# Router logits by a held weight and four column tiles in a fused transformer, mixture and scan kernel

### What does this kernel compute?

```python
# end of layer 0
x = x + s * g
xn = _layernorm(x, axis=-1)                       # eps 1e-5
# start of layer 1's mixture; its input is that xn, T = 2048 tokens of H = 128
xf = xn.reshape(T, H)
xr = xf * rsqrt(mean(xf * xf, axis=-1, keepdims=True) + 1.19e-7)
logits = xr @ router_w.T                          # 8 experts
probs = softmax(logits); topk_p, topk_i = top_k(probs, 2)
...
shared = silu(x @ sg) * (x @ su) @ sd
```

### Which lines change?

- Router logits: the 8-column router weight, padded with zeros to 32 columns, is held as the stationary operand and 512 tokens at a time stream past it; the four token parts go to four column tiles of the array. The result has experts on partitions, is copied to SBUF by ScalarE, and is turned by four transposes that stand behind the first slice of the shared expert.
- The router weight, the `below` matrix and the shared expert's three weights are loaded in stage 3. They lie in the space of `dtr_even`, a tile of the scan, whose first load now waits for the end of the shared expert.
- The mean square of `XN` is no longer summed in stage 4. It is worked out on POOL in stage 3 from the variance of `X` and the norm's scale: four small steps for part 0, four for part 1, four for parts 2 and 3 together, set between the steps that the norm needs.

```diff
@@ stage 3, POOL
                         link = Chain(pool, s_pch)
+                        link(nc.gpsimd.memset(w_r, 0.0))
                         link(nc.gpsimd.memset(neghalf[:, :], -0.5))
+
+                        def root_of_x(b, n=1):
+                            c = slice(4 * b, 4 * (b + n))
+                            link(nc.gpsimd.tensor_tensor(rn_x[:, c], rstw[:, c], rstw[:, c], ALU.mult))
+                            link(nc.gpsimd.tensor_tensor(rn_x[:, c], rn_x[:, c], mw[:, c, 1], ALU.mult))
+                            link(nc.gpsimd.tensor_scalar(rn_x[:, c], rn_x[:, c], 1.1920929e-07, None, ALU.add))
+                            link(nc.gpsimd.tensor_tensor(rn_x[:, c], rn_x[:, c], neghalf[:, 0:4 * n], ALU.pow))
...
                         for b in range(B):
                             scale_and_offset(b, mw, rstw, ofw, 1)
+                            if b in (1, 2):
+                                root_of_x(b - 1)
+                        root_of_x(2, 2)
@@ stage 3, SyncE (new)
+                        sp.wait_ge(s_pch, 1)
+                        for dst, src in ((w_r[:, 0:NE], A["w_router"]), (below, A["below"])):
+                            sp.dma_start(dst, src).then_inc(s_wr, 16)
+                        for dst, src in ((w_sg, A["w_sg"]), (w_su, A["w_su"]), (w_sd, A["w_sd"])):
+                            sp.dma_start(dst, src).then_inc(s_w4, 16)
@@ stage 4, SyncE
-                    for dst, src in ((w_r[:, :], A["w_router"]), (below[:, :], A["below"])):
-                        sp.dma_start(dst, src).then_inc(s_wr, 16)
-                    for dst, src in ((w_sg[:, :], A["w_sg"]), (w_su[:, :], A["w_su"]), (w_sd[:, :, :], A["w_sd"])):
-                        sp.dma_start(dst, src).then_inc(s_w4, 16)
...
+                    sp.wait_ge(s_od, at(3, 1, 1))
                     sp.wait_ge(s_dt, 2)
                     sp.dma_start(dt_dram[0].rearrange("(h p) t -> p h t", p=P), dt[:, :, :]).then_inc(s_dst0, 16)
@@ stage 4, POOL
-                    pool.wait_ge(s_ms4, 1)
-                    link(nc.gpsimd.tensor_scalar(cols[:, 0, :], cols[:, 0, :], 1.0 / D, 1.1920929e-07, ALU.mult, ALU.add))
-                    nc.gpsimd.tensor_tensor(cols[:, 0, :], cols[:, 0, :], neghalf[:, :], ALU.pow).then_inc(s_rn4, 1)
@@ stage 4, TensorE
-                    for t in range(NT):
-                        last = mm(r_bank[:, NE * t:NE * t + NE], XT[:, t // 4, P * (t % 4):P * (t % 4) + P], w_r[:, :], start=True, stop=True)
+                    for c in range(4):
+                        last = mm(r_bank[32 * c:32 * c + 32, :], w_r, XT[:, c, :], start=True, stop=True, tile_position=(0, 32 * c), skip_group_check=True)
                     last.then_inc(s_lg4, 1)
+
+                    def turn_logits():
+                        pe.wait_ge(s_lgk, 1)
+                        for t in range(4):
+                            last = nc.tensor.transpose(x_bank[:, P * t:P * t + P], lgT[:, P * t:P * t + P], ident[:, :])
+                        last.then_inc(s_lg4, 1)
...
                         shared(0, (f,))
+                        if f == 0:
+                            turn_logits()
@@ stage 4, ScalarE
+                    act.wait_ge(s_lg4, 1)
+                    nc.scalar.activation(lgT[:, :], r_bank[:, :], ACT.Copy).then_inc(s_lgk, 1)
@@ stage 4, VectorE
-                    TT(sq[:, :, :], XN[:, :, :], XN[:, :, :], ALU.mult).then_inc(s_sq4, 1)
-                    dve.wait_ge(s_sq4, 1)
-                    nc.vector.tensor_reduce(cols[:, 0, :], sq[:, :, :], AX.X, ALU.add).then_inc(s_ms4, 1)
...
-                    dve.wait_ge(s_rn4, 1)
-                    dve.wait_ge(s_lg4, 1)
-                    link(TT(pr[:, :, :], r_bank[:, 0:NT * NE].rearrange("p (t e) -> p t e", e=NE), wide(cols[:, 0, :]), ALU.mult))
+                    dve.wait_ge(s_lg4, 2)
+                    by_chunk = lambda a: a.rearrange("p (c t) e -> p t c e", t=4)
+                    link(TT(by_chunk(pr[:, :, :]), x_bank[:, :].rearrange("p (t c e) -> p t c e", t=4, c=4)[:, :, :, 0:NE], by_chunk(wide(rn_x[:, :])), ALU.mult))
```

More of the change, by code:

```diff
@@ L68, in build_stages @@
         tap_dram = nc.dram_tensor("taps_of_layers", [3, P, 4, 256], fp32).ap()
+        s_wr, s_w4 = (keep.enter_context(nc.semaphore(name)) for name in ("router_loaded", "shared_loaded"))
         keepx = ExitStack()
         X = sb(keepx, "X", [P, NT, D])
+        rn_x = sb(keepx, "rn_x", [P, NT])
         XR = sb(keepx, "XR", [P, NT, D + 2])
@@ L1103, in _ @@
                         settle(2, UNITS - 1)
+            keepd = ExitStack()
+            keep.push(keepd)
+            dtr_even = keepd.enter_context(nc.sbuf_tensor("dtr_even", [P, 8, 512], fp32, side="right"))
+            w_sg = dtr_even[:, 0:2, :].rearrange("p a b -> p (a b)")
+            w_su = dtr_even[:, 2:4, :].rearrange("p a b -> p (a b)")
+            w_sd = dtr_even[:, 4:6, :].rearrange("p a (f d) -> p (a f) d", d=D)
+            w_r, below = dtr_even[:, 6, 0:32], dtr_even[:, 6, P:2 * P]
             st3 = ExitStack()
@@ L1124, in build_stages @@
                 ofw = sb(st3, "ofw3", [P, NT])
-                neghalf = sb(st3, "neghalf3", [P, 4])
+                neghalf = sb(st3, "neghalf3", [P, 8])
                 sem = lambda name: st3.enter_context(nc.semaphore(name))
@@ L1135, in build_stages, with _ @@
                 with nc.Block() as block:
+                    @block.sync
+                    def _(sp):
+                        sp.wait_ge(s_pch, 1)
[3 more added lines that the diff above has]
+                            sp.dma_start(dst, src).then_inc(s_w4, 16)
                     @block.gpsimd
@@ L1149, in scale_and_offset @@
                             nc.gpsimd.tensor_scalar(o[:, c], moments[:, c, 0], -1.0, None, ALU.mult)
-                            link(nc.gpsimd.tensor_tensor(r[:, c], r[:, c], neghalf[:, :], ALU.pow))
+                            link(nc.gpsimd.tensor_tensor(r[:, c], r[:, c], neghalf[:, 0:4], ALU.pow))
                             nc.gpsimd.tensor_tensor(o[:, c], o[:, c], r[:, c], ALU.mult).then_inc(s_fac, 1)
@@ L1312, in build_stages @@
         dbc = top("dbc", [P, 512])
-        dtr_even = top("dtr_even", [P, 8, 512])
         scaled_0 = top("scaled_0", [P, 4, 8, 4, 32])
@@ L1352, in build_stages @@
             xg_dram = nc.dram_tensor("expert_rows", [ROWS, D + 2], fp32).ap()
[L1353 to L1356, removed]
             w_rg = [sb(st4, f"w_rg{i}", [P, 512]) for i in range(2)]
@@ L1359, in build_stages @@
             w_rd = [sb(st4, f"w_rd{i}", [P, 4, D]) for i in range(2)]
-            below = sb(st4, "below_sb", [P, P])
             ones = sb(st4, "ones4", [P, P])
@@ L1369, in build_stages @@
             part_of = sb(st4, "part_of", [P, 2, 3])
-            neghalf = sb(st4, "neghalf4", [P, NT])
+            lgT = sb(st4, "logits_by_expert", [P, 512])
             base_row = sb(st4, "base_row", [P, NT, NE])
@@ L1381, in build_stages @@
             hid = sb(st4, "hid4", [P, 2, 8, 512])
-            sq = hid[:, 1, 0:4, :].rearrange("p a (t d) -> p (a t) d", d=D)
             tap_in = sb(st4, "tap_in", [P, 256])
@@ L1393, in build_stages @@
             sem = lambda name: st4.enter_context(nc.semaphore(name))
-            s_wr = sem("router_loaded")
-            s_w4, s_w8 = sem("shared_loaded"), [sem(f"expert_loaded{i}") for i in range(2)]
+            s_w8 = [sem(f"expert_loaded{i}") for i in range(2)]
             s_xg = [sem(f"rows_loaded{i}") for i in range(2)]
-            s_lg4, s_sq4, s_ms4, s_rn4, s_x4, s_e4, s_sel, s_rk, s_rows = map(sem, ("logits4", "squares4", "meansq4", "rnorm4", "logits_shifted", "exps4", "selected", "ranks", "rows_known"))
+            s_lg4, s_lgk, s_x4, s_e4, s_sel, s_rk, s_rows = map(sem, ("logits4", "logits_copied4", "logits_shifted", "exps4", "selected", "ranks", "rows_known"))
             s_dch, s_pch, s_clr, s_zf, s_scat = map(sem, ("vector_steps4", "pool_steps4", "cleared4", "rows_cleared_x_stored", "scattered"))
@@ L1505, in _ @@
                     link = Chain(pool, s_pch)
-                    link(nc.gpsimd.memset(neghalf[:, :], -0.5))
                     nc.gpsimd.memset(zeros[:, :, :], 0.0).then_inc(s_clr, 1)
@@ L1642, in _ @@
                     pe.wait_ge(s_sel, 1)
-                    mm(x_bank[:, 0:P], below[:, :], sel[:, :, :].rearrange("p t e -> p (t e)"), start=True, stop=False)
+                    mm(x_bank[:, 0:P], below, sel[:, :, :].rearrange("p t e -> p (t e)"), start=True, stop=False)
                     mm(x_bank[:, 0:P], ones[:, :], cum[0][:, 0:NT, :].rearrange("p t e -> p (t e)"), start=False, stop=True).then_inc(s_rk, 1)
```

### Where does the old version spend its time?

How to read it: one execution, slowest core, us unless ns; L and a number is a source line. 1 busy time by engine, 2 the same in 40 slices (tenths; PEclk the granted TensorE clock), 3 DMA queues, 4 the chain that set the end, 5 groups by cost and what they waited for, 6 DMA issues and landing times. The chain is left out here.

```text
span 1312.7 us, 21677 instructions
## 1 busy us (share of the span) xinstructions
PE 1145.6 (87%) x6667; PEld 613.5 (47%) x6667; DVE 1093.4 (83%) x1507; ACT 1042.1 (79%) x1804; POOL 931.4 (71%) x777
## 2 busy tenths in 40 slices
PE   6466899999629999988999999999999999999885
PEld 4461244455415656753444444444544444444442
DVE  8967898999675323339999999999999999999997
ACT  4346999999352224379999999999999999999992
POOL 6733422223473451367999999999999999999995
PEclk9786999999958999999999999999999999999998
DMA  2122233333118216434144414442442254234420
GB/s 71 34 88 91 81 98 124 126 118 100 33 39 270 88 39 162 131 84 110 53 99 107 106 47 96 104 103 54 107 109 71 71 107 114 59 76 105 107 65 16
DMA packets 89059, 120.18 MB, mean 92 GB/s; under 512 B 17869, under 2 KB 49464, under 8 KB 88576
## 3 DMA queue, kind: packets, MB, share of 16 engines
q1 hardware_dynamic: 82688, 101.59, 30.6%
q0 software_dynamic: 6272, 17.38, 4.3%
HBM read 92.28 MB, written 27.45 MB: 91 GB/s over the span
## 5 line engine op out<-in xcount | busy, mean ns | idle before, releaser
L2120 POOL TENSOR_TENSOR hcm<-hs,Cc 128x1024 f32<-128x1024 f32 x255 | 600.0, 2372 | 26.4 <-DVE hs L2503 20.6
L2503 DVE TENSOR_TENSOR_SCAN hs<-decay,dbx 128x512 f32<-128x512 f32 x512 | 586.7, 1200 | 23.3 <-PE dbx L2237 12.6
L2237 PEld LDWEIGHTS dbx<-ident_sb,scaled 128*128 128x128 f32 x2048 | 228.7, 142 | 285.0 <-DVE hs L2503 160.7
L2237 PE MATMUL dbx<-ident_sb,scaled 128*128 128x128 f32 x2048 | 313.3, 284 | 39.3 <-DVE hs L2503 36.0
L2378 ACT ACTIVATE scaled<-duT,BT 128x256 f32<-128x256 f32 x579 | 267.1, 506 | 0.2 <-PE dbx L2237 0.2
L2396 ACT ACTIVATE decay<-dtr_even,a_all 128x512 f32<-128x512 f32 x256 | 178.8, 722 | 3.0 <-DVE hs L2503 1.7
L2396 ACT ACTIVATE decay<-dtr_odd,a_all 128x512 f32<-128x512 f32 x256 | 178.0, 721 | 2.1 <-DMA dtr_odd<-dt_turn 1.4
L2255 PE MATMUL y_bank<-hcm,fold_sb 128*32 128x512 f32 x1024 | 138.4, 613 | 2.4 <-POOL hcm L2120 2.2
L962 ACT ACTIVATE ex<-tt 128x2048 f32<-128x2048 f32 x64 | 124.4, 1943 | 2.5 <-DVE tt L1012 1.8
L2168 PE MATMUL slots<-XT,w_tap 128*128 128x512 f32 (+1 forms) x224 | 115.9, 599 | 3.1 <-DVE scaled L2494 2.9
L1011 DVE TENSOR_TENSOR tt<-bank_l,gt 128x512 f32<-128x512 f32 x128 | 87.1, 680 | 12.9 <-ACT gt L955 10.9
(11 more groups left out here) (379 smaller groups left out, 1889.9 us busy)
## 6 DMA issues: line engine op xcount, KB each, us to landing
Cc<-bc_turn SPq DMA_DIRECT2D x256, 64.0 KB, 2.1
dtr_even<-dt_turn SPq DMA_DIRECT2D x32, 512.0 KB, 8.6
dtr_odd<-dt_turn SPq DMA_DIRECT2D x32, 512.0 KB, 8.5
dt_turn<-dt SPq DMA_DIRECT2D x16, 512.0 KB, 2.8
hid<-in_conv_row SPq DMA_DIRECT2D x4, 512.0 KB, 5.8
shares_of_tokens<-zeros SPq DMA_DIRECT2D x2, 1024.0 KB, 8.6
w_rg<-in_w_rg SPq DMA_DIRECT2D x8, 256.0 KB, 3.0
w_ru<-in_w_ru SPq DMA_DIRECT2D x8, 256.0 KB, 3.7
```

What stands on the lines that cost most here:

```text
L2120: nc.gpsimd.tensor_tensor(hcm[:, r - 1:r + 1, :], hs[:, p % HR - 1:p % HR + 1, :], Cc[:, k:k + 1, :].broadcast_to([P, 2, 512]), ALU.mult). ...
L2237: last = nc.tensor.transpose(dbx[bank_of[p]][:, P * kk:P * kk + P], scaled[buffer_of(l, b, k)][:, kk, g, :, :].rearrange("p j c -> p (j c) ...
L2503: nc.vector.tensor_tensor_scan(hs[:, p % HR, :], dec[:, p % DR, :], dbx[bank_of[p]][:, :], 0.0, ALU.mult, ALU.add).then_inc(s_sc, 1)
```

### How long did it take before?

| what | before |
| --- | --- |
| median of 3 runs | 1312.37 us (1311.99 to 1314.21) |
| the profiled execution's own time, its span | 1314.49 us, 1312.7 us |
| busy: PE, DVE, ACT, POOL | 87%, 83%, 79%, 71% of the span |
| stage 3, and stage 4 up to the first expert rows | about 340 to 388.4 us, from 388.6 us |
| granted TensorE clock, share of full: 372 to 402 us, 402 to 412, 412 to 560 | 0.50, 0.92, 1.00 |
| DMA, 391 to 402 us | 323 to 421 GB/s, the queues full |
| PE busy, 391 to 480 us | all of it |
| row gathers of stage 3 (L1142) on POOL | 16, about 1.0 us each and 0.30 us between them |
| existing matmuls in four column tiles, 128*32, 512 columns (L2255) | 138.4 us busy for 1024 instructions, at a clock near 1.00 |
| shared expert, one matmul instruction of 512 columns | 0.86 us apart at clock 0.50, 0.43 us at 1.00 |

### Faster or slower?

The kernel now needs 0.6% more time.

| | before | changed |
| --- | --- | --- |
| median of the paired runs | 1312.80 us (1311.99 to 1314.21, 4 runs) | 1321.59 us (1320.80 to 1324.00, 4 runs) |
| ratio | 1 | 1.006, 95% interval 1.0046 to 1.0074 |
| span of the profiled execution | 1312.7 us | 1321.9 us |
| mean granted TensorE clock, share of full | 0.953 | 0.952 |

The account below looks back on a forecast made before the run. It took the end of stage 3, set by a POOL and ScalarE chain, and stage 4's first 15 us, until routing stops feeding TensorE, as what matters. +3.6 and -2.0 gave +1.6: 1314.0 us, 8 in 10 within 1310.6 and 1317.0.

Parts of the forecast that it names:

- The step that failed: Loads moved into stage 3 and the later store of dt: claimed to have slack, with no time added for them.
- the sentence that TensorE is full behind the first slices: Stage 4 behind slice 2: TensorE is full, so what is won or lost there reaches the end; no size given.
- Stage 4: Its first 15 us: VectorE begins routing 7.2 us after the opening instead of 9.1, a gain of about 2 us.
- the nine microseconds of TensorE: Start of stage 4: about 2 us waiting for router weights and 7.0 us of 32 short matmuls become two microseconds.
- Stage 3: Its end: POOL's added steps make the last offset 3.0 to 3.6 us later; +3.6 us in the sum.
- the memset: Stage 3, an extra memset ahead of the gathers: adds 0.3 us.
- The two pieces: POOL's mean-square roots ahead of part 3's scale in stage 3: four steps each, 2 to 3 us while VectorE is busy.
- POOL's idle 1 us: End of stage 3, ahead of part 3's scale: POOL idles only about 1 us there.
- The two together: Sum of +3.6 us in stage 3 and -2.0 us in stage 4: +1.6 us, for 1314.0 us.
- The rival that I named: POOL's steps fit gaps for under 1.5 us, clock rises earlier: 1309.5 us; faster by over 0.2% was given 0.12.

### Why was the prediction wrong?

The forecast was 1314.0 us with 1310.6 to 1317.0; the changed kernel took 1321.59 us, 8.8 above the kernel before.

**The main cause** is one wait on SyncE. The store of `dt` was held until the shared expert's last matmul, because `w_sd` now lies in `dtr_even`. With that one line added to the kernel before and nothing else, the time was 1321.05 us against 1313.86 (+7.2). With the change but without that line, and `w_sd` in a tile of its own for it, it was 1316.70 us (+2.8). The held store put the 2 MB load of `dtr_even` 2.3 us ahead of the rows of expert 2 instead of 5.7. Those rows landed later, TensorE's wait for them went from 1.19 to 4.38 us, and the granted clock fell behind it (0.66 from 522 to 527 us): matmuls of 0.70 us took 1.43 and 1.27. At the down projection of expert 2 the changed kernel was 5.6 us behind, where it had been 0.8 behind at the last product of the shared expert. With the store still held and the load cut in four parts that stand behind experts' weights, the wait was gone and the time 1315.36 us against 1313.84 (+1.5). DMA: Bandwidth & Descriptors in the Trainium skill (Queues, rings and completion order) says that on each DMA engine descriptors are consumed in ring order. By that rule rows asked for behind 2 MB of one queue start behind them. The trace agrees: the last part of the load landed at 521.86 us and the rows, asked for at 511.51, let TensorE go at 522.57, 0.7 us behind, as in the kernel before (517.90 and 518.57).

**The step that failed** is the sentence "the early loads and the later store of dt have slack". The store's own slack was there: in the kernel before, the scan that reads `dtr_even` begins at 578 us, 60 us after the load has landed. I asked when the transferred data is needed, and not what stands behind the transfer in its queue. The row that told it was in the trace of before: TensorE already waited 1.19 us for expert 2's rows, and for no other expert's. The same row goes against the sentence that TensorE is full behind the first slices and passes on to the end whatever is won or lost there. A wait that already ends last has no slack, and whatever moves a large load towards it lengthens it.

**Stage 4** was forecast to gain 2.0 us up to slice 2. From the stage's first instruction on POOL to VectorE's product of slice 2 it went from 18.1 to 16.3 us, a gain of 1.9. The size is right, its two halves were not seen. VectorE's routing began 3.0 us sooner within the stage (6.4 us against 9.4), helped by a clock that had already risen at the transposes: granted 1.00 from 397 to 403 us, where the kernel before stood at 0.50 up to 402. But TensorE then idled 3.83 us ahead of slice 2, and its first pair of matmuls there took 1.93 us instead of 1.02, at a granted clock of 0.66 from 403 to 408 us. That the nine microseconds of TensorE would mostly turn into idle time was right; TensorE took 1.93 us for the router's matmuls, against the 2.2 forecast.

**Stage 3** was forecast to lose 3.3 us by POOL's roots and 0.3 by the memset. From the first offset of `X` to the last it grew from 9.4 to 11.9 us, by 2.5. The two pieces took 2.4 and 1.9 us, about as forecast, and POOL's idle 1 us was credited. What was not: the scale of part 2 now ran beside VectorE's batch-norm statistics and no longer beside its `TENSOR_TENSOR` steps, and its two small steps took 0.23 us each instead of 0.58 and 0.64. The memset put the first gather 0.2 us later in the stage; the gathers themselves took 21.0 us against 21.7 in these two executions, which hides it. A term that the forecast lacked is the stage's end: POOL, whose last root ended 1.0 us ahead of ScalarE's last copy, entered stage 4 0.8 us behind that copy and not 0.3.

**The two together** were forecast at +1.6 us. The traces have +0.8 at the last product of the shared expert. Counted from the start of stage 3 to that product, three kernels with the old routing took 157.4 to 157.9 us and four with the new one 158.1 to 158.7. Two kernels that differ in the change alone, both with the load in one same late place, differ by 0.9 us (1320.77 and 1319.90). With the roots behind the last norm and the load spread the whole change is level with the kernel before (1314.06 against 1313.84). So the term was of the right sign and about half the forecast size.

**What stays open** is a part of the loss that arises in stage 5, where nothing was changed: 4.1 us of the 9.2 by which the two spans differ, and all of the 2.7 us by which the trace of the kernel with the change but without the held store ends later. With the held store alone, the kernel before took 5.0 us longer from the last product of the shared expert to the first scan, and 3.8 us longer in stage 5. From the first scan to the end the trace of the kernel before took 733.8 us. The seven other traces took 735.4 to 737.9, and those of the kernel before with only the store held (737.6) or only the load moved (735.6) are among them. So the new routing is not needed for a longer stage 5. The traces of the kernel before and the changed one differ there by stretches of half clock. Over eight scans, from the start of the ninth to that of the seventeenth, the kernel before took 16.7 us at a granted clock of 1.00. The changed one took 18.1, and its window of 18 us there has 0.88:

```profile
591.40:608.10 16.70, 12.29 (x86) 6.29 (x86) 15.79 (x14) 16.45 (x32) 12.63 (x6) 1.00 0.21 66
```

```profile
597.00:615.00 18.00, 13.91 (x86) 7.13 (x86) 15.70 (x14) 16.40 (x32) 12.54 (x6) 0.88 0.16 52
```

Near the end the windows of 9 us have 0.88 (from 1304 us) and 0.50 (from 1311), and the stretch behind the last scan is 1.8 us longer. These are single executions. Whether the held store or the routing brings these stretches about, or they fall differently from run to run, is not shown; the runs of the kernel before alone range over 6 us.

**The rival that I named**, small steps fitting into POOL's gaps and an earlier clock, lay on the wrong side. The clock did rise earlier, but it fell again while TensorE idled, and POOL's steps cost 2.5 us net and not under 1.5. No rival named the queue, so the range had no room for it.

### What carries over to other kernels?

When a tile takes over another's space, the new wait moves the transfers behind it, and each of them has to be followed to its neighbours in the queue, not only to its reader. A large load that nobody needs soon (here 2 MB, 12.6 us from its first issue to its last landing) did least harm when it was cut up and put between the small loads that are needed. Look first at the waits of the kernel before that already end in a DMA, however short: they mark the places with no slack. And a faster step on one engine gains only up to the next product that another engine owes it.

### What did the runs show of the hardware that I had not expected?

- A load on SyncE's queue delays stores that POOL issues. With the 2 MB load issued at 556 us, POOL waited 7.68 us for its own indirect stores where it had waited 1.63, and 7.43 in the changed kernel with the load in the same place. The Trainium skill (Trainium Kernel Development and Optimization, Key Constraints) says that transfers issued from SyncE, ScalarE and POOL run on the same 16 DMA engines and interleave; the trace agrees with the sharing, and the price is in these two numbers.
- Where POOL's roots stood at the end of stage 3, its first instruction of stage 4 came 1.80 us after its last one of stage 3, in all five traces. ScalarE's last one needed less: in the kernel before, and in both its variants, POOL's next stage began 0.26 us after it. A small step that POOL takes last can so end a stage that ScalarE seemed to end.
- POOL's small steps for the norm's scale took 0.55 to 0.64 us beside VectorE's `TENSOR_TENSOR` and 0.22 to 0.24 us beside its batch-norm statistics or beside nothing.
- POOL's power to -0.5 took 1.03 us for 4 columns (in some places up to 1.51), 1.67 for 8 and 2.93 for 16. One call for all parts is cheaper than four, if it stands where nobody waits for it.
- One and the same load of 2 MB, moved by one edit, cost the kernel before 7.2 us where it was held for the shared expert's end and met TensorE's rows, and 6.0 us where it was issued at 556 us and met POOL's stores.
